# Depthwise taps of one channel chunk as 64-row diagonal matmuls with even and odd pixels as outputs, a centred output projection, and a new order of work

## The edit

Four things change. (1) The matmuls of v1's taps use 64 rows of the array each: row tile 0 takes channels 0 to 63, row tile 1 channels 64 to 127. The 128 output columns are 64 channels at even pixels and the same 64 channels at odd pixels; a weight matrix thus holds, for one row offset dy and one of four column shifts, a tap for the even and a tap for the odd pixels, and the moving operand is every second pixel of all 32 rows. An image takes 3 x 4 x 3 x 2 = 72 matmuls on 64 rows instead of 9 x 3 x 2 = 54 on 128. The pixels of v1 then stand in another order, and k and v0 are transposed by pixel parity to match. (2) The output weights are centred over the output channels, so that the projection has zero mean; the second layer norm then has no mean and bias: ScalarE squares the values with a running sum, in place of VectorE's statistics, aggregation and bias. (3) Image 0 has two buffers for tap products instead of three. (4) The orders of all engines, the bank list and the order of stores are drawn anew.

```diff
-N_ADD_BUF = 3
+N_ADD_BUF = [2, 3]
+ROWS, SHIFTS = P // 2, 4
...
+        pair_mask = sb("pair_mask", [P, 2, ROWS])
-        diag_hi = {name: sb("diag_hi_" + name, [P, TAPS, P], F32R) for name in DIAG_CHUNKS}
+        diag_hi = {name: sb("diag_hi_" + name, [P, 3 * SHIFTS, P], F32R) for name in DIAG_CHUNKS}
...
+        def dw_parity(n, name, b):
+            return rows3(dw[n][name])[:, b // 2 * BLK:b // 2 * BLK + BLK, b % 2::2]
+        def both_parities(t, name, tap):
+            at = 2 * (tap // 3 * SHIFTS + tap % 3)
+            return t[name][:].rearrange("p s (i c) -> p (s i) c", i=2)[:, at:at + 4:3, :]
...
+            def clear_weights(name):
+                for t in (diag_hi, diag_lo):
+                    nc.gpsimd.memset(t[name][:].bitcast(F32), 0.0).then_inc(diag_blank, 1)
...
-                    nc.gpsimd.tensor_scalar(diag_hi[name][:, tap, :], ident, w, None, ALU.mult).then_inc(diag_rounded, 1)
+                    nc.gpsimd.tensor_scalar(both_parities(diag_hi, name, tap), pair_mask[:], w, None, ALU.mult).then_inc(
+                        diag_rounded, 1)
...
+            def center_out():
+                dve.wait_ge(wout_in, 16)
+                nc.vector.tensor_reduce(mean_out_w[:], woutT[:], axis=AX_X, op=ALU.add).then_inc(wout_mean, 1)
+                ...
+                for c in range(CC):
+                    nc.vector.tensor_scalar(woutT[:, c, :], woutT[:, c, :], mean_out_w[:, c:c + 1], None,
+                                            ALU.subtract).then_inc(wout_centred, 1)
...
+            def ln_eps(n, q):
+                ...
+                nc.vector.tensor_scalar(t["var"][:, blocks], t["var"][:, blocks], EPS, None, ALU.add).then_inc(
+                    done[n]["ln_eps1"], 1)
...
+            def ln_squares(n, r):
+                bank, b, turn = slot(n, "out", r)
+                act.wait_ge(filled[b], turn + 1)
+                for k in range(2):
+                    blk = 2 * r + k
+                    nc.scalar.activation(yT[n][:, blk, :], bank[:, k * C:(k + 1) * C], ACT.Square, scale=C ** -0.5,
+                                         accum_out=ln[1][n]["var"][:, blk:blk + 1]).then_inc(done[n]["ln_squares1"], 1)
...
-            def depthwise(n, name, h, dy):
+            def depthwise(n, name, dy):
...
-                rows = slice(h * H // 2 + dy, (h + 1) * H // 2 + dy)
-                for dx in range(3):
-                    tap = 3 * dy + dx
-                    for i, (w, v) in enumerate(((diag_hi, pad_hi), (diag_hi, pad_lo), (diag_lo, pad_hi))):
-                        last = mm(bank[:], w[name][:, tap, :], v[name][:, rows, dx:dx + W],
-                                  start=tap == 0 and i == 0, stop=tap == TAPS - 1 and i == 2)
+                groups = [slot(n, "dw_" + name, g)[:2] for g in range(2)]
+                for shift in range(SHIFTS):
+                    for i, (w, v) in enumerate(((diag_hi, pad_hi), (diag_hi, pad_lo), (diag_lo, pad_hi))):
+                        for g, (bank, b) in enumerate(groups):
+                            of = slice(g * ROWS, (g + 1) * ROWS)
+                            last = mm(bank[:], w[name][of, dy * SHIFTS + shift, :], v[name][of, dy:dy + H, shift:shift + W - 1:2],
+                                      start=dy == 0 and shift == 0 and i == 0, stop=dy == 2 and shift == SHIFTS - 1 and i == 2)
...
-                two_blocks(n, "kT", "k", r)
+                two_blocks(n, "kT", "k", r, dw_parity)
...
-                    pe.wait_ge(wout_in, 16)
+                    pe.wait_ge(wout_centred, CC)
```

More of the change, by code:

```diff
@@ L90 @@
     ("clear", 0): [
-        ("pad", "k1"), ("pad", "v0"), ("pad", "q1"), ("lo", "v1"), ("hi", "v1"), ("pad", "k0"), ("pad", "q0"),
+        ("pad", "v0"), ("pad", "q0"), ("pad", "k1"), ("hi", "v1"), ("pad", "k0"), ("pad", "q1"), ("lo", "v1"),
     ],
-    ("context_out", 0): [1, 0],
+    ("context_out", 0): [0, 1],
     ("context_out", 1): [1, 0],
-    ("diagonals", 0): [("v1", 0), ("v1", 1), ("v1", 2)],
-    ("diagonals_lo", 0): [("v1", 2), ("v1", 1), ("v1", 0)],
+    ("diagonals", 0): [("v1", 1), ("v1", 2), ("v1", 0)],
+    ("diagonals_lo", 0): [("v1", 2), ("v1", 0), ("v1", 1)],
     ("hi_v1", 0): [1, 0],
-    ("hi_v1", 1): [0, 1],
+    ("hi_v1", 1): [1, 0],
     ("k_last_tap", 0): [0, 1],
@@ L102 @@
     ("k_max", 1): [1, 0],
[L103 to L114, removed]
+    ("ln_aggr0", 0): [3, 2, 0, 1],
+    ("ln_aggr0", 1): [2, 3, 0, 1],
+    ("ln_bias0", 0): [3, 2, 0, 1],
+    ("ln_bias0", 1): [2, 3, 0, 1],
+    ("ln_eps1", 0): [0, 1, 2, 3],
+    ("ln_eps1", 1): [2, 3, 0, 1],
+    ("ln_pow0", 0): [3, 2, 0, 1],
+    ("ln_pow0", 1): [2, 3, 0, 1],
+    ("ln_pow1", 0): [0, 1, 2, 3],
+    ("ln_pow1", 1): [2, 3, 0, 1],
+    ("ln_squares1", 0): [1, 0, 2, 3],
+    ("ln_squares1", 1): [2, 3, 0, 1],
     ("ln_stats0", 0): [3, 2, 0, 1],
     ("ln_stats0", 1): [2, 3, 0, 1],
-    ("ln_stats1", 0): [2, 3, 1, 0],
-    ("ln_stats1", 1): [1, 0, 3, 2],
     ("product", 0): [
-        ("q1", 0), ("k0", 0), ("k0", 1), ("v0", 2), ("v0", 0), ("v0", 1), ("k1", 0), ("k1", 1), ("k1", 2), ("v0", 3),
+        ("q1", 0), ("k0", 0), ("k0", 1), ("k1", 0), ("v0", 0), ("v0", 1), ("k1", 1), ("v0", 2), ("k1", 2), ("v0", 3),
     ],
     ("product", 1): [
-        ("q1", 0), ("q1", 1), ("q0", 0), ("q1", 2), ("q0", 1), ("k1", 0), ("q0", 2), ("k0", 0), ("k1", 1), ("k0", 1),
-        ("k1", 2), ("v0", 0), ("k1", 3), ("k0", 2), ("v0", 1), ("v0", 2), ("k0", 3), ("v0", 3),
-    ],
[L126 to L131, removed]
+        ("q1", 0), ("q0", 0), ("q1", 1), ("q0", 1), ("q1", 2), ("k1", 0), ("q0", 2), ("k0", 0), ("k1", 1), ("k0", 1),
+        ("k1", 2), ("v0", 0), ("k1", 3), ("k0", 2), ("v0", 1), ("k0", 3), ("v0", 2), ("v0", 3),
+    ],
+    ("q_exp", 0): [0, 2, 1, 3],
+    ("q_exp", 1): [3, 0, 2, 1],
+    ("q_shift", 0): [0, 2, 3, 1],
+    ("q_shift", 1): [3, 0, 1, 2],
+    ("q_sum", 0): [2, 3, 1, 0],
+    ("q_sum", 1): [3, 2, 1, 0],
     ("xln_out", 0): [2, 3, 0, 1],
-    ("xln_out", 1): [2, 1, 0, 3],
+    ("xln_out", 1): [3, 2, 0, 1],
 }
@@ L178 @@
         "qmul", "stored"]
-SEMS += [f"ln_{stage}{i}" for stage in ("stats", "aggr", "eps", "rstd", "bias") for i in range(2)]
+SEMS += ["ln_stats0", "ln_aggr0", "ln_eps0", "ln_rstd0", "ln_bias0", "ln_squares1", "ln_eps1", "ln_rstd1"]
 CHUNK_SEMS = [[stage + c for c in VEC_CHUNKS[n] for stage in ("tap_", "added_")] + [c + "_hi" for c in PE_CHUNKS[n]]
@@ L253, in build @@
         k_tap = sb("k_tap", [P, HW])
-        tap_product = [[sb(f"tap_product{n}_{i}", [P, HW]) for i in range(N_ADD_BUF)] for n in range(NB)]
+        tap_product = [[sb(f"tap_product{n}_{i}", [P, HW]) for i in range(N_ADD_BUF[n])] for n in range(NB)]
         kmax = [sb(f"kmax{n}", [P, CC]) for n in range(NB)]
@@ L266, in ln_tiles, with ln_moments @@
         def ln_tiles(name):
-            tiles = {k: sb(f"{name}_{k}", [P, BLK]) for k in ("var", "rstd", "bias")}
-            return tiles | {"stats": sb(name + "_stats", [P, BLK, 6]), "mv": sb(name + "_mv", [P, BLK, 2])}
+            return {k: sb(f"{name}_{k}", [P, BLK]) for k in ("var", "rstd")}
+        def ln_moments(name):
+            return {"bias": sb(name + "_bias", [P, BLK]), "stats": sb(name + "_stats", [P, BLK, 6]),
+                    "mv": sb(name + "_mv", [P, BLK, 2])}
         gn = [gn_tiles(n) for n in range(NB)]
         ln = [[ln_tiles(f"ln{i}_{n}") for n in range(NB)] for i in range(2)]
+        for n in range(NB):
+            ln[0][n].update(ln_moments(f"ln0_{n}"))
+        mean_out_w = sb("mean_out_w", [P, CC])
         banks = [ctx.enter_context(nc.psum_tensor(f"bank{b}", [P, HALF], F32)) for b in range(len(FILLS))]
@@ L364, in _ @@
             band(group_avg[:], GROUP, 1)
+            pool.wait_ge(blank, 4)
+            for i in range(2):
+                if i:
+                    pool.wait_ge(pair_ready, i)
+                nc.gpsimd.affine_select(out=pair_mask[:], in_=pair_mask[:], compare_op=ALU.not_equal, fill=1.0, base=-i * ROWS,
+                                        pattern=[[0, 2], [-1, ROWS]], channel_multiplier=1).then_inc(pair_ready, 1)
             pool.wait_ge(blank, 3)
@@ L404, in add_product @@
                                     accum_op=ALU.add).then_inc(done[n]["added_" + name], 16)
-            clear_pad("k1")
-            clear_pad("v0")
+            clear_pad("v0")
+            clear_weights("v1")
+            diagonals("v1", 1)
+            gn_pow(0, 0)
+            clear_pad("q0")
+            clear_pad("k1")
+            clear_hi("v1")
+            diagonals("v1", 2)
+            gn_pow(0, 1)
+            diagonals("v1", 0)
+            clear_pad("k0")
             clear_pad("q1")
+            gn_pow(1, 0)
+            ln_pow(0, 0, 3)
+            ln_pow(0, 0, 2)
+            ln_pow(0, 0, 0)
             clear_lo("v1")
[L410 to L419, removed]
-            ln_pow(0, 0, 3)
-            ln_pow(0, 0, 0)
             ln_pow(0, 0, 1)
@@ L720, in layer_norm @@
                     blk = 2 * r + k
```

(402 more changed lines are left out.)

483 lines of the change are left out of this document (188 added, 295 removed), and 29 rows, old and new, of tables (FILLS, TAP_BUFFER).

## The program it belongs to

```python
x = x + _L0_conv_ref(_gn(x), ...)      # group norm, then channel attention through a 256x256 matrix
x = x + _L1_conv_ref(_gn(x), ...)      # group norm, then the block below

def _L1_conv_ref(fmap, g_norm, wq1, wq_dw, wk1, wk_dw, wv1, wv_dw, w_out, g_out):
    x = chan_ln(fmap, g_norm)                       # layer norm over the 256 channels of each pixel
    q = dwconv3(conv1x1(x, wq1), wq_dw)             # 1x1 convolution, then 3x3 depthwise convolution
    k = dwconv3(conv1x1(x, wk1), wk_dw)
    v = dwconv3(conv1x1(x, wv1), wv_dw)
    ...                                             # 8 heads of 32 channels, 1024 pixels
    q = jax.nn.softmax(q, axis=-1) * SCALE          # over the 32 channels of a head
    k = jax.nn.softmax(k, axis=-2)                  # over the pixels
    context = jnp.einsum('bnd,bne->bde', k, v)      # sum over all pixels
    out = jnp.einsum('bnd,bde->bne', q, context)
    ...
    out = jax.nn.silu(out)
    out = conv1x1(out, w_out)
    return chan_ln(out, g_out)                      # the second layer norm
```

## Where the time went without the edit

| | before |
|---|---|
| time, median of 3 runs | 200.08 us (198.5 to 213.46) |
| profiled execution: its own time | 200.33 us |
| profiled execution: span of the slowest core (3) | 198.6 us |
| spans of all cores | 195.4 to 198.6 us |
| TensorE (PE) matmul busy | 175.6 us, 88%, 918 matmuls |
| VectorE (DVE) busy | 156.2 us, 79% |
| ScalarE (ACT) busy | 121.5 us, 61% |
| GpSimd (POOL) busy | 56.0 us, 28% |
| mean granted TensorE clock, core 3 | 0.988 |

### One profiled run, no edit

One profiled execution on the slowest core, in us unless ns is written; L12 is line 12 of the kernel. 1 busy time (PEld: TensorE's weight loads), 2 busy tenths in 40 slices (PEclk: granted clock), 3 DMA queues, 4 the chain that ended last, 5 costly groups with the idle time before them and its releaser, 6 DMA issues. The chain is left out here.

```text
span 198.6 us, 2945 instructions; the slowest of 8 cores (195.4 to 198.6 us)
## 1 busy us (share of the span) xinstructions
PE 175.6 (88%) x918; PEld 139.5 (70%) x918; DVE 156.2 (79%) x341; ACT 121.5 (61%) x191; POOL 56.0 (28%) x79
## 2 busy tenths in 40 slices
PE   0399999999999999999989999699799797999950
PEld 0398999569988886557767778478688476766840
DVE  0566259559879999989899999779987987985890
ACT  2001500005677697868798998798896999445640
POOL 8919300021400211173811132251331300005410
PEclk9999999999999999999999999999999999999995
DMA  6993000000000235929559769899999675000074
GB/s 153 254 308 137 0 3 2 0 0 3 0 0 7 44 62 106 182 55 186 110 106 181 136 124 191 162 188 191 193 189 196 133 135 106 0 0 0 2 265 161
DMA packets 6351, 21.20 MB, mean 107 GB/s; under 512 B 832, under 2 KB 832, under 8 KB 6208
## 3 DMA queue, kind: packets, MB, share of 16 engines
q0 software_dynamic: 4032, 14.68, 39.2%
q1 hardware_dynamic: 2304, 6.33, 10.2%
HBM read 4.23 MB, written 2.10 MB: 32 GB/s over the span
## 5 line engine op out<-in xcount | busy, mean ns | idle before, releaser
L745 DVE SCALAR_TENSOR_TENSOR plane_q<-pad_q,params,plane_q 128x1024 f32<-128x1024 f32 x25 | 31.7, 1283 | 3.3 <-DMA plane_q<-tap_product 2.8
L745 DVE SCALAR_TENSOR_TENSOR plane_g<-pad_k,params,plane_g 128x1024 f32<-128x1024 f32 x15 | 19.2, 1281 | 2.1 <-DMA plane_g<-tap_product 1.1
L1606 PE MATMUL bank<-plane_h_f32r,convT_hi 128*128 128x512 f32 x48 | 19.9, 415 | 0.4 <-DVE plane_l_f32r L729 0.4
L378 POOL TENSOR_TENSOR ln_rstd<-ln_var,minus_half 128x2 f32<-128x2 f32 x16 | 12.8, 834 | 25.7 <-DVE ln_var L704 25.7
L403 POOL DMA_DIRECT2D plane_g<-tap_product x13 | 11.6, 889 | 29.8 <-DMA plane_g<-tap_product 17.3
L1606 PE MATMUL bank<-plane_h_f32r,convT_lo 128*128 128x512 f32 x48 | 19.0, 396 | 0.0
L1606 PE MATMUL bank<-plane_l_f32r,convT_hi 128*128 128x512 f32 x48 | 19.0, 395 | 0.0
L1192 ACT ACTIVATE tap_product<-pad_k,params 128x1024 f32<-128x1024 f32 x13 | 14.9, 1154 | 5.9 <-DMA plane_g<-tap_product 2.8
L1126 ACT ACTIVATE plane_g<-bank,gn_columns 128x512 f32<-128x512 f32 x6 | 4.3, 776 | 19.7 <-DVE gn_columns L667 19.7
L1620 PE MATMUL bank<-pad_hi_v,diag_hi_v 128*128 128x512 f32 x36 | 15.4, 428 | 1.1 <-DVE pad_lo_v L752 1.1
L1585 PE MATMUL bank<-x,wmid 128*128 128x512 f32 x32 | 15.4, 605 | 0.0
(11 more groups left out here) (170 smaller groups left out, 440.8 us busy)
## 6 DMA issues: line engine op xcount, KB each, us to landing
plane_g<-tap_product POOLq DMA_DIRECT2D x13, 512.0 KB, 5.0
plane_t<-tap_product POOLq DMA_DIRECT2D x8, 512.0 KB, 5.8
plane_q<-tap_product POOLq DMA_DIRECT2D x7, 512.0 KB, 4.8
x<-in_x SPq DMA_DIRECT2D x4, 512.0 KB, 8.9
result<-x SPq DMA_DIRECT2D x8, 256.0 KB, 2.5
wmid<-in_w_mid SPq DMA_DIRECT2D x1, 1028.0 KB, 10.1
conv_raw<-in_w_conv SPq DMA_DIRECT2D x1, 768.0 KB, 13.7
woutT<-in_w_outT SPq DMA_DIRECT2D x1, 256.0 KB, 13.6
```

The costliest lines, as they stand in the source:

```text
L378: nc.gpsimd.tensor_tensor(ln[i][n]["rstd"][:, blocks], ln[i][n]["var"][:, blocks], minus_half[:, blocks], ALU.pow).then_inc(done[n][f"ln_r ...
L745: nc.vector.scalar_tensor_tensor(acc, seen, taps[:, COLUMN[name], tap:tap + 1], acc, ALU.mult, ALU.add).then_inc(done[n]["tap_" + name], 1)
L1606: last = mm(bank[:], w[:, k, col:col + P], half(v, k, h), start=i == 0, stop=i == len(parts) - 1)
```

## Timing with the edit

Slower: a run takes 2.3% more time than it did.

The changed kernel takes 203.52 us (median of 4 runs, 203.47 to 204.3) against 199.35 us before, measured beside it (median of 4 runs). The ratio is 1.0233, with a 95% interval of 1.0169 to 1.0297: slower, clear of noise; whether by more than 2% is open.

The account below looks back on a forecast made before the run. It took no engine to be idle for long from 90 to 155 us, and TensorE, held up by the second layer norm, to bound the tail: 200.1 - 3 (diagonal matmuls) - 2 (tail) = 195.1 us, range 189.5 to 203 us.

Parts of the forecast that it names:

- two matmuls on 64 rows run side by side: v1's diagonal matmuls on TensorE: the two row tiles of a pair work at once; held likelier, three to one.
- a pair takes one turn of 0.243 us: TensorE's diagonal matmuls: 72 turns of 0.243 us take 17.5 us against 26.2 us for 108, 8.7 us less TensorE work.
- 3 us of a gain of 8.7 us of TensorE time reach the end: From 90 to 155 us: VectorE is almost as full and loses nothing, so 3 of 8.7 us count on the path.
- The discount: From 90 to 155 us: only 3 us of the 8.7 us less TensorE work counted on the path.
- the second layer norm and the orders bring 2 us: Near the tail: VectorE loses 9.1 us less about 1.5, one hop goes, image 0's transposes issue earlier; 2 us gained.
- Sixteen squares: ScalarE's added work for the second layer norm: half a microsecond each, 8 us, half of them for image 1.
- denser diagonals: On GpSimd: these, with fewer product buffers for image 0, cost about 0.
- The strongest way to the other side: Row tiles run one after the other: 144 turns take 35.0 us, adding some 6 us against 2 gained; ends at 204 us.

## Looking back

### Why the prediction missed

- **That two matmuls on 64 rows run side by side** was put at three to one, without a trace that had such a pair. It held: both matmuls of a pair start and end at the same time, and with neighbouring pixels read instead, a pair takes 0.245 us, as long as one matmul on 128 rows. The Trainium skill, TensorEngine Tiling (Array Packing), section Key Properties, says that different tiles can load weights and multiply in parallel; the trace agrees.
- **That a pair takes one turn of 0.243 us, so that 72 pairs take 17.5 us** is the step that failed. The turn was taken from matmuls that read neighbouring pixels, while the new ones read every second one; the prediction did not ask what that costs. A pair took 0.458 us: 72 x 0.458 = 33.0 us against 108 x 0.243 = 26.2. It is the reading, not the tiles: a matmul on all 128 rows with every second pixel also took 0.46 us, and a pair that read 16 neighbouring pixels of each row took 0.263. The Trainium skill, SBUF — State Buffer, in the note on cachelines of its section Door 1: The DMA port swizzle, says that two accesses to one 16-byte line are enough for full bandwidth, and also that each access that crosses to a new line pays a penalty. Every second float32 makes two accesses to a line, and by the first of these the pairs would have taken about 0.25 us, an estimate from the run with neighbouring pixels; the measured 0.458 us goes against it here, and decides. A crossing comes with every second pixel read instead of with every fourth; that this is what doubles the time, no run here shows.
- **This is the main cause of the slower kernel.** With the diagonal matmuls of before put back and all else left changed, the kernel took 198.4 us, 0.6% less than before; with the new ones 203.5. The whole loss, and more, is the 5.1 us that the new matmuls cost, with the pixel order that they ask for. Image 0's alone stand 3.9 us longer on the chain of work that ended last (17.1 us against 13.2).
- **That 3 us of a gain of 8.7 us of TensorE time reach the end** could be checked by reading neighbouring pixels, which leaves v1's values wrong and moves nothing else of the changed kernel: TensorE's time for these matmuls was 8.9 us below that of the old nine-tap matmuls in the same orders, but for the order of pixels (20.6 against 29.5), and the kernel took 196.1 us against 198.4, 2.3 us less. The discount was right in kind; the reason given, a full VectorE, is part of it. With neighbouring pixels VectorE is busy 62.4 us of the stretch from 90 to 155 us and TensorE 56.9, and the chain that ended last is 47% of the span TensorE and 8% transfers that add tap products, where in the changed kernel TensorE is 66% and these transfers are not on it. Even with pairs at the price assumed, the kernel was about 3.4 us faster than the kernel before (196.1 against about 199.5 us beside it, 1.7%) and not 5. The discount does not hold the other way: 5.3 us more of these matmuls (7.3 us of TensorE's whole time) cost 5.1 us. In the changed kernel TensorE is the fullest engine of that stretch (60.9 us, VectorE 54.4), and its matmuls stand back to back on the chain from 87.7 to 108 us. 33.2 us more of them, with every second pixel read on all 128 rows, cost 30.3 us.
- **That the second layer norm and the orders bring 2 us** was a little high: 1.2 us. VectorE's statistics, aggregation and bias shrank by the 9.1 us forecast and the centring took the 1.5 us forecast, but VectorE also took over six normalisations of 128x256 from ScalarE (0.48 us each), and its time fell by 6.2 us in all. Sixteen squares with the read of their sum took 9.4 us on ScalarE, not 8. GpSimd, whose denser diagonals were put at nothing, is busy 60.5 us instead of 56.0; what that costs at the end is within the 1.2 us. The new orders and the norm were not timed apart, so what each gives is open.
- **The strongest way to the other side** was put as row tiles that run one after the other, 144 turns or 35.0 us, ending at 204 us. The time came out so, by another mechanism: half-rate pairs cost the same as full-rate matmuls one by one. Telling them apart needs the start times of a pair, not the sum.

### What to carry to other kernels

When a change cuts the number of turns, ask whether a turn still costs the same: take its duration from a matmul with the same step between the elements it reads, and if no row has that step, give it a price of its own in the sum. Packing can pay here if the operand is laid out so that what a matmul reads lies side by side, for instance with even and odd pixels stored as separate planes when the padded plane is written (not tried; the runs with neighbouring pixels, 196.1 and 196.5 us, are an estimate of what it could reach if such a store costs nothing). In this kernel, where several engines are near full, TensorE time saved below the level of before reached the end in small part (2.3 of 8.9 us) and time added above it almost in full (5.1 of 5.3, 30.3 of 33.2 us).

### What the runs showed of the hardware

The half-rate reading does not follow TensorE's clock. After a wait of 3.3 us for VectorE the granted clock of the changed kernel is at its lower level of 1.2 GHz from 128 to 130 us, and pairs still follow every 0.46 us:

```profile
128.00:130.00 2.00, 1.77 (x8) 0.50 0.93 174
...
129.29 0.68 PE L1700 MATMUL bank<-pad_hi_v,diag_lo_v 64*128 64x512 f32 x2
129.75 0.68 PE L1700 MATMUL bank<-pad_hi_v,diag_hi_v 64*128 64x512 f32 x2
130.21 0.68 PE L1700 MATMUL bank<-pad_lo_v,diag_hi_v 64*128 64x512 f32 x2
```

In the kernel with the nine-tap matmuls put back, the same wait is followed by the same lower clock, and there it costs TensorE time: two matmuls took 0.85 us instead of 0.49. (In the kernel before, this wait was 1.1 us and the granted clock stayed at 1.00.)

```profile
124.00:126.00 2.00, 2.00 (x7) 0.59 0.93 174
126.00:128.00 2.00, 2.00 (x7) 0.55 1.02 188
...
125.43 1.05 PE L1701 MATMUL bank<-pad_hi_v,diag_hi_v 128*128 128x512 f32 x2
126.28 1.05 PE L1701 MATMUL bank<-pad_lo_v,diag_hi_v 128*128 128x512 f32 x2
```

So at half clock a matmul over every second pixel costs little more than one over neighbouring pixels (0.46 against 0.43 us a turn), and at full clock nearly twice as much (0.458 against 0.243). The time of the first does not change with the granted clock, that of the second does; that the first is held by how fast the operand comes is a reading of these numbers, and no run here shows it apart.
